# The second attention's keys and values made in earlier stages, queries alone in the projection stage

### What is the reference?

```python
x = x + tanh(g_xattn[0]) * attention_0(layernorm(x), ctx)
x = x + tanh(g_ffn[0]) * (routed_experts_0(layernorm(x)) + shared_expert_0(layernorm(x)))   # 64 experts, top 6, 96 rows each
# second attention, 16 heads of 16
q = layernorm(x) @ Wq.T + bq
k = ctx @ Wk.T + bk
v = ctx @ Wv.T + bv
x = x + tanh(g_xattn[1]) * (softmax(q @ k.T * scale) @ v) @ Wo.T
x = x + tanh(g_ffn[1]) * experts_1(layernorm(x))                                         # 8 experts, top 2
```

### What was edited?

Keys are made in `route_0`: eight matmuls a chunk stand among the router's, ScalarE adds the bias and rounds two of the three parts, GpSimd makes the two remainders. Values are made in `moe_0` during the search, stored as 17 numbers a head (16 and a one) in place of 32; the shared expert does four first layers and two second layers before the search ends, a third second layer right after it, and the rest in pieces among the experts. `project_1` keeps the queries alone, its parts in two buffers. The preset of the second router's slots moves from `attention_1` to `moe_0`. The blocks that clear the counters end without GpSimd's drain.

```diff
-    with nc.Block() as block:
+    with nc.Block(no_gpsimd_drain=True) as block:          # clear_counters
...
 def route_0(nc, m):
...
+            def store_keys(n, i, u):
+                sp.wait_ge(hi_done, n + 1)
+                apart(m, sp)
+                sp.wait_ge(mid_done, n + 1)
+                sp.wait_ge(lo_done, n + 1)
+                for c in range(PARTS):
+                    for e in range(2):
+                        dst = m.qk[1][bass.ds(n, 1)].rearrange("b (t e) c r s -> r (b t) e c s", e=2)[:, :, e, PARTS - 1 - c]
+                        sp.dma_start(dst, cut[u][c][e * P // 2:(e + 1) * P // 2, :, :]).then_inc(part_out[u], 16)
...
+                    pool.tensor_tensor(cut[u][2][:, :, :], rest[:, :, :], cut[u][1][:, :, :], ALU.subtract).then_inc(lo_done, 1)
...
+                    pool.tensor_tensor(rest[:, :, :], full[:, :, :], cut[u][0][:, :, :], ALU.subtract).then_inc(rest_done, 1)
...
+            def keys(n, u, e):
+                at_least(pe, full_done, DT * (n - 1) + e + 1)
+                for d in range(DT):
+                    last = pe.matmul(ps[:, KB + e, :], wk[:, d, e * P:(e + 1) * P], cT[u][:, d, :],
+                                     start=(d == 0), stop=(d == DT - 1))
+                last.then_inc(k_done, 1)
...
                     last.then_inc(tr_done, 1)
+                    pe.wait_ge(ctx_in[u], 16 * i + 16)
+                    keys(n, u, 0)
                     pe.wait_ge(hT_out, DT * (n + 1))
...
                     last.then_inc(l_done, 1)
+                    keys(n, u, 1)
...
 def moe_0(nc, m):
...
-    EARLY = 5
-    EVERY = 2
+    EARLY_H, EARLY_S = 4, 3
+    ORDER = (("v", 0), ("v", 1), ("h", 0), ("v", 2), ("v", 3), ("h", 1), ("v", 4), ("v", 5), ("s", 0), ("v", 6), ("v", 7),
+             ("h", 2), ("s", 1), ("h", 3))
+    PIECES = [(n, piece) for n in range(EARLY_S, B) for piece in range(0 if n >= EARLY_H else FT, 2 * CT)]
...
-            if e % EVERY or e // EVERY >= 2 * CT * (B - EARLY):
-                return None
-            return EARLY + e // EVERY // (2 * CT), e // EVERY % (2 * CT)
+            for i, piece in enumerate(PIECES):
+                if i * 5 // 3 == e:
+                    return piece
+            return None
...
+                    vt = v[n % 2][:, :, t, :].rearrange("p g (j w) -> p g j w", w=VP)[:, :, :, 0:HD]
+                    pool.tensor_tensor(vt, vt, vb[:, :].rearrange("p (g j w) -> p g j w", g=NGRP, w=HD), ALU.add).then_inc(v_biased, 1)
...
+            def values(n):
...
+                for t in range(CT):
+                    for d in range(DT):
+                        last = pe.matmul(ps[:, VB + n % 2 * 2 + t // 2, (t % 2) * D:(t % 2 + 1) * D], cT[n % 2][:, d, t * P:(t + 1) * P],
+                                         wv[:, d, :], start=(d == 0), stop=(d == DT - 1))
...
-                if r % 3 == 2:
-                    add_shared(r // 3)
+                if r == 9:
+                    add_shared(0)
             dve.wait_ge(moved, 32)
             for r in range(ROUNDS):
                 find(both[:, :], first[:, r * R8:(r + 1) * R8], 2 * ROUNDS + 2 * r)
+                if r == 8:
+                    add_shared(1)
             slots()
-            for n in range(ROUNDS // 3, B):
+            for n in range(2, B):
                 add_shared(n)
...
 def project_1(nc, m):
...
             def body(n, i, u, ahead):
...
                 if ahead:
                     statistics(n + 1, i + u, 1 - u)
-                remainders(1)
+                dve.wait_ge(hi_done, n + 1)
+                dve.wait_ge(lo_done, n)
+                dve.tensor_tensor(rest[:, :, :], full[:, :, :], part[u][0][:, :, :], ALU.subtract).then_inc(rest_done, 1)
                 if ahead:
                     normalised(n + 1)
-                for w in range(2):
...
-                last_part(1)
-                remainders(0)
-                last_part(0)
+                dve.wait_ge(mid_done, n + 1)
+                dve.tensor_tensor(part[u][2][:, :, :], rest[:, :, :], part[u][1][:, :, :], ALU.subtract).then_inc(lo_done, 1)
...
 def attention_1(nc, m):
...
-            sp.dma_start(m.slots1[0:SLOTS, :].rearrange("(p s) a -> p (s a)", p=P),
-                         spare.rearrange("p r s a -> p (r s a)")).then_inc(spare_out, 16)
...
-                    last = pe.matmul(ps[j * VW:(j + 1) * VW, O, :], va[g][:, b, j * VW:(j + 1) * VW],
+                    last = pe.matmul(ps[j * VW:j * VW + VP, O, :], va[g][:, b, j * VP:(j + 1) * VP],
                                      pr[:, (HG * b + j) % NPR, :], start=(b == 0), stop=(b == CT - 1),
                                      tile_position=(0, j * VW))
...
-    m.v = dram("v_heads", (T, H1 * VW))
+    m.v = dram("v_heads", (B, NGRP, P, CT * HG * VP))
```

More of the change, by code:

```diff
@@ L412, in _ @@
             turns(dve, body)
+H1, HD = 16, 16
+HG = 4
+NGRP = H1 // HG
+PARTS = 3
+KS = 6 * HD
+VW = 32
+VP = HD + 1
 E0, K0, F0, SF = 64, 6, 128, 512
@@ L454, in route_0 @@
         key = [sb(f"b_key{u}", [P, CT, E0]) for u in range(2)]
+        cT = [sb(f"k_cT{u}", [P, DT, S]) for u in range(2)]
+        wk = sb("k_wk", [P, DT, D])
+        kb = sb("k_kb", [P, DT])
+        full = sb("k_full", [P, DT, S])
+        rest = sb("k_rest", [P, DT, S])
+        cut = [[sb(f"k_part{u}{c}", [P, DT, S], BF16) for c in range(PARTS)] for u in range(2)]
         ps = ctx.enter_context(nc.psum_tensor("b_ps", [P, 8, 512], F32))
+        KB = 4
         w_in = sem("b_w_in")
@@ L478, in route_0 @@
         keyT_out = sem("b_keyT_out")
+        wk_in = sem("k_w_in")
+        kb_in = sem("k_b_in")
+        ctx_in = [sem(f"k_ctx_in{u}") for u in range(2)]
+        k_done = sem("k_done")
+        full_done = sem("k_full_done")
+        hi_done = sem("k_hi_done")
+        rest_done = sem("k_rest_done")
+        mid_done = sem("k_mid_done")
+        lo_done = sem("k_lo_done")
+        part_out = [sem(f"k_part_out{u}") for u in range(2)]
         block = ctx.enter_context(nc.Block())
@@ L510, in body @@
                       .then_inc(h_out[u], 16)
+                    if not (isinstance(n, int) and n in (0, B - 1)):
+                        sp.wait_ge(k_done, DT * n)
+                        load_ctx(n + 1, 1 - u)
                 if b:
@@ L528, in _, with inverse, body @@
                       allow_small_or_imprecise_dtypes=True).then_inc(keyc_made, 1)
[L529 to L533, removed]
+            def inverse(n):
+                pool.wait_ge(ve_done, n + 1)
+                pool.tensor_tensor(rstd[:, :], ve[:, :], m.minus_half[:, 0:CT], ALU.pow).then_inc(rstd_done, 1)
+            def body(a, b):
+                if a:
+                    n, i, u = a
+                    if not (isinstance(n, int) and n + 1 >= B):
+                        pool.wait_ge(h_done, CT * (n + 1))
+                        inverse(n + 1)
                     pool.wait_ge(hT_out, DT * (n + 1))
@@ L551, in body @@
                     last.then_inc(tr_done, 1)
+                    if isinstance(n, int) and n == 0:
+                        pe.wait_ge(wk_in, 16)
+                    pe.wait_ge(ctx_in[u], 16 * i + 16)
+                    keys(n, u, 0)
                     pe.wait_ge(hT_out, DT * (n + 1))
@@ L572, in _, with keys_out @@
         def _(act):
+            act.dma_start(kb[:, :], m.ins["bk"]).then_inc(kb_in, 16)
+            def keys_out(n, e):
+                act.wait_ge(k_done, DT * n + e + 1)
+                at_least(act, rest_done, n)
+                act.activation(full[:, e, :], ps[:, KB + e, :], ACT.Identity, bias=kb[:, e:e + 1]).then_inc(full_done, 1)
             def body(a, b):
@@ L580, in body @@
                         act.activation(hT[u][:, d, :], ps[:, d, :], ACT.Copy).then_inc(hT_out, 1)
+                if b:
+                    nb, ib, ub = b
+                    act.wait_ge(rest_done, nb + 1)
+                    act.activation(cut[ub][1][:, :, :], rest[:, :, :], ACT.Copy).then_inc(mid_done, 1)
+                if a:
+                    if isinstance(n, int) and n == 0:
+                        act.wait_ge(kb_in, 16)
+                    keys_out(n, 0)
                     act.wait_ge(l_done, n + 1)
@@ L585, in body @@
                                    scale=-1.0).then_inc(ex_done, 1)
+                    keys_out(n, 1)
+                    act.wait_ge(full_done, DT * (n + 1))
+                    at_least(act, part_out[u], 32 * PARTS * i)
+                    act.activation(cut[u][0][:, :, :], full[:, :, :], ACT.Copy).then_inc(hi_done, 1)
                 if b:
-                    n, i, u = b
-                    act.wait_ge(keyT_done, n + 1)
-                    act.activation(m.keyT[:, bass.ds(n * 2 * P, 2 * P)], ps[:, 3, 0:2 * P], ACT.Copy).then_inc(keyT_out, 1)
+                    act.wait_ge(keyT_done, nb + 1)
+                    act.activation(m.keyT[:, bass.ds(nb * 2 * P, 2 * P)], ps[:, 3, 0:2 * P], ACT.Copy).then_inc(keyT_out, 1)
             steps(act, body)
@@ L720, in moe_0 @@
```

(144 more changed lines are left out.)

139 lines of the change are left out of this document (39 added, 100 removed).

### What does the profiler show before the change?

How to read it: one execution, slowest core, us unless ns; L and a number is a source line. 1 busy time by engine, 2 the same in 40 slices (tenths; PEclk the granted TensorE clock), 3 DMA queues, 4 the chain that set the end, 5 groups by cost and what they waited for, 6 DMA issues and landing times. The chain is left out here.

```text
span 1893.5 us, 28365 instructions
## 1 busy us (share of the span) xinstructions
PE 1621.7 (86%) x7445; PEld 972.9 (51%) x7446; DVE 935.4 (49%) x2261; ACT 682.0 (36%) x1411; POOL 497.8 (26%) x575
## 2 busy tenths in 40 slices
PE   7998549677774875999999999839999999999998
PEld 4666436455542441333333333326666666666665
DVE  3655786600004777888887878433222222222222
ACT  2221111033332451776666666602222222222222
POOL 0001110177771112001122112242323232323232
PEclk9998559788856995999999999959999999999999
DMA  4002430077755998455554455221212121212121
GB/s 139 24 32 90 162 105 8 15 154 157 159 122 151 308 297 213 87 128 126 137 138 125 123 135 139 92 87 21 35 29 35 29 35 29 35 29 35 29 35 27
DMA packets 167615, 182.52 MB, mean 96 GB/s; under 512 B 30977, under 2 KB 143393, under 8 KB 166401
## 3 DMA queue, kind: packets, MB, share of 16 engines
q1 hardware_dynamic: 140642, 147.78, 27.6%
q0 software_dynamic: 25920, 33.60, 10.7%
q10 hardware_dynamic: 992, 0.40, 0.1%
HBM read 113.97 MB, written 66.13 MB: 95 GB/s over the span
## 5 line engine op out<-in xcount | busy, mean ns | idle before, releaser
L2251 PE MATMUL d_ps<-W,d_xT 128*128 x1136 | 369.6, 469 | 1.2 <-ACT d_xT L2303 1.2
L1916 DVE TENSOR_REDUCE t_nm<-t_ps 128x1 f32<-128x512 f32 x512 | 317.4, 683 | 33.5 <-PE t_ps L1671 31.4
L1843 ACT ACTIVATE t_pr<-t_ps 128x512 f32<-128x512 f32 x512 | 269.6, 603 | 123.7 <-PE t_ps L1714 122.4
L2342 DVE SCALAR_TENSOR_TENSOR d_a<-d_th,d_ps 128x352 f32<-128x352 f32 x142 | 74.1, 522 | 437.1 <-ACT d_th L2312 333.1
L2251 PEld LDWEIGHTS d_ps<-W,d_xT 128*128 128x128 f32 x1136 | 206.4, 192 | 116.2 <-issue 27.2
L1671 PE MATMUL t_ps<-W 96*128 96x512 bf16 x512 | 203.1, 399 | 48.1 <-DVE t_nm L1916 24.6
L2290 PE MATMUL d_ps<-W,d_bT 128*128 (+1 forms) x852 | 209.6, 388 | 0.7 <-DVE d_bT L2358 0.7
L1714 PE MATMUL t_ps<-W 108*128 108x512 bf16 x512 | 193.9, 383 | 4.8 <-DVE f_x L1942 1.8
L2290 PEld LDWEIGHTS d_ps<-W,d_bT 128*128 128x128 f32 (+1 forms) x852 | 150.6, 190 | 39.2 <-issue 24.5
L2205 POOL DMA_INDIRECT d_xg<-rows,d_idx x71 | 69.9, 984 | 380.7 <-DMA d_idx<-slots 309.2
L1723 PE MATMUL t_ps<-t_pr,t_va 128*32 128x512 f32 x1024 | 136.4, 605 | 0.1
(11 more groups left out here) (239 smaller groups left out, 2323.7 us busy)
## 6 DMA issues: line engine op xcount, KB each, us to landing
e_w<-in_w SPq DMA_DIRECT2D x128, 128.0 KB, 2.8
qk<-p_part SPq DMA_DIRECT2D x96, 128.0 KB, 3.3
W<-qk SPq DMA_DIRECT2D x64, 192.0 KB, 3.6
acc<-b_zero SPq DMA_DIRECT2D x8, 1024.0 KB, 10.6
p_acc<-acc SPq DMA_DIRECT2D x16, 512.0 KB, 5.9
v_heads<-p_v SPq DMA_DIRECT2D x8, 1024.0 KB, 5.3
W<-qk SPq DMA_DIRECT2D x64, 128.0 KB, 3.9
t_va<-v_heads SPq DMA_DIRECT2D x32, 256.0 KB, 4.7
```

The lines of the kernel that those rows point to most:

```text
L1843: act.activation(pr[:, x % NPR, :], ps[:, p_bank(s, j), :], ACT.Exp, scale=float(HD) ** -0.5)\
L1916: dve.tensor_reduce(nm[u][:, x:x + 1], ps[:, turn(g, x), :], AX.X, ALU.max, negate=True)\
L2251: last = pe.matmul(ps[:, HB + 2 * half + w, 0:HH], xT[u][:, d, :], m.W[:, bass.ds(off + ((w * DT + d) * H2 + half * HH), HH)], start=(d == ...
L2342: dve.scalar_tensor_tensor(a[:, half, :], th[:, half, :], 1.0, ps[:, HB + 2 * half, 0:HH], ALU.add, ALU.mult)\
```

### What were the times without the change?

| | |
|---|---|
| median of 3 runs | 1892.34 us (1889.66 to 1892.6) |
| profiled execution, its time / its span | 1895.45 us / 1893.5 us |
| TensorE busy | 1621.7 us (86%) |
| VectorE busy | 935.4 us (49%) |
| ScalarE busy | 682.0 us (36%) |
| GpSimd busy | 497.8 us (26%) |
| bytes moved by DMA | 182.52 MB |

### What happened to the run time?

The kernel now needs 0.91% less time.

The changed kernel takes 1873.12 us (median of 4, 1872.22 to 1875.34) against 1891.0 us (median of 4, 1888.23 to 1892.6) for the kernel before on the same chip. The ratio is 0.9909, with a 95% interval of 0.9892 to 0.9926: faster by about 18 us. The profiled spans are 1873.6 and 1893.5 us.

The account below looks back on a forecast made before the run. Limits were taken stage by stage: VectorE and TensorE in the router, TensorE in the search, gathers and scatters among experts, a serial loop in projections. 10 - 6 + 4 - 18 - 4 = -14 us gave 1878 us, 8 in 10 between 1850 and 1902.

Parts of the forecast that it names:

- Projections, 18 us less forecast: Projection stage: transfers fill it, over half the bytes leave, and with a shorter store queue it loses about 18 us.
- a serial loop of the queries: Projection stage: normalising through remainder in series, about 13 us a chunk against 15, becomes the limit instead of transfers.
- the matmuls were put at 4.7 us a chunk: Projection loop: query matmuls counted as 4.7 us of the about 13 us a chunk.
- the way forecast for a slower kernel: Router clock stays at 0.50, keys costing about 30 us, and falls to it in projections: 1910 us; slower 0.24.
- Router, 10 us more forecast: Router: keys' matmuls partly fill TensorE's waits, clock rises to 1.00, TensorE and VectorE about equal per chunk; about 10 us more.
- a clock that stays low, the main danger named: Router: clock stays at 0.50, so the keys cost about 30 us there; part of the 1910 us slower case.
- Search, 6 us less forecast: Search for rows: later addition gives VectorE about 12 us back, but values keep TensorE full nearly to the end; 6 off.
- Experts, 4 us more forecast: Experts: one more shared chunk goes among them, their gathers and scatters setting the pace; 4 us more.
- Attention's start and the counter clearing, 4 us less forecast: Attention's start without the slot filling, and cheaper counter clearing: about 4 us less together.

### Why was the prediction right, and where only its sum was?

The forecast was 1878 us, between 1850 and 1902, and 1873.1 was measured. The main cause of the gain is the one it named: the projection stage was held by its transfers. Taking the keys and values out of it removed 18 MB, and it became 19.8 us shorter (125.9 to 106.1). With 18 MB of other transfers put back, and none of the work, the stage took 128.4 us and the kernel 1894.5, about the time of the kernel before (1892.5). Whether the bytes or the number of the transfers count was not told apart. Three further terms nearly cancel: a wait in the search and a drain gave back 12.2 and 6.9 us, and the router took 24.5.

- *Projections, 18 us less forecast, 19.8 measured.* The step was that the transfers give way to a serial loop of the queries of about 13 us a chunk; it is 12.7, against 14.6 before. Inside the loop a term was off: the matmuls were put at 4.7 us a chunk, which is eight times the mean of 592 ns. That was a misreading: matmuls overlap, and the 28.8 us of the group are 3.6 a chunk. In the kernel after they take 6.3, with the granted clock at 0.62 in place of 0.89 and TensorE busy for 9.0 us in 15 in place of 13.3. That part of the way forecast for a slower kernel did come; in return normalising, transposes and copies overlap and take 3.5 us (661.24 to 663.67 for the first two, 1.09 for the copies) where 4.6 were put.
- *Router, 10 us more forecast, 24.5 measured.* This step failed. The forecast priced the keys' matmuls on TensorE against VectorE's time per chunk and took GpSimd's two new subtractions as free, since GpSimd was idle. The clock did rise, from 0.50 to 0.77, and the logits' matmuls fell from 425 to 296 ns each, so a clock that stays low, the main danger named, is not what cost the time. But VectorE, which sets the pace there, is held by GpSimd: a copy of 24 numbers took 1062 ns on average instead of 194, and the normalising 703 instead of 408. Adding up the six VectorE groups that became longer (normalising 9.5, the copy 6.9, choosing 2.3, the keys of the search 1.7, the sum of weights 1.4, the biased scores 1.0) gives 22.8 us; VectorE's way through the stage grew by 20.1 (111.8 us against 91.7), as it waits less elsewhere. The other 4.4 us are at the stage's end, where the search waits at the barrier for 6.9 us in place of 2.5 while the last key parts are being stored; the forecast had no term for that, and no run tested it. With the subtractions cut to 16 of 512 columns the copy took 181 ns, the search began 15.7 us earlier and the kernel took 1854.6 us. With half of the keys' matmuls left out the search began at 299.4 us, against 299.5 with all of them.
- *Search, 6 us less forecast, 12.2 measured.* The wait was read rightly: VectorE stood for 13.6 us at its first addition, and stands for 1.1 now. The forecast took half of it off again because TensorE, full with the values, would end the search; TensorE was full, but VectorE did not wait for it at the search's end: there TensorE waited 1.1 us for VectorE's result. With the additions alone moved in the kernel before, its search fell from 92.5 to 84.2 us and the kernel to 1881.4.
- *Experts, 4 us more forecast, 1.1 less measured.* The twelve further pieces of the shared expert fit between the transfers, at a TensorE clock of 0.77 to 1.00 up to 575 us, where it was 0.50 from 530 us on before. The 1.1 us themselves are within the spread: this stretch took 203.3 and 199.7 us in two traces with the experts of before, and 197.4 to 202.2 in five with those of after. No trace shows the 4 us more.
- *Attention's start and the counter clearing, 4 us less forecast, 10.7 measured.* The drain alone is 6.9 of it: put back, it brought the gap between the experts and the projections from 16.4 to 23.2 us. The attention's 3.8 us were not tested; the smaller values and the slot filling that left its start are both candidates, and part of it may be spread (539.9 and 537.6 us in two traces with the attention of before, 532.3 to 536.1 in five with that of after).

So the sum was near for the right main reason, but with an error of 14 us in the router against 20 us the other way (6 in the search, 5 in the experts, 7 in the drain and the attention, 2 in the projections). That these nearly cancel is luck.

The Trainium skill, "SBUF — State Buffer", section "Who interferes with whom", says that GpSimd shares a port pair with VectorE, and that a VectorE copy or tensor_scalar in a two-port mode, or an operation with two inputs in SBUF, is fully blocked while GpSimd holds it. By that rule a blocked copy cannot end before the GpSimd instruction does; the trace agrees, 242.44 against 242.40 us, though the profile does not name the copy's mode. The same section of the Trainium skill says that a reduction never contends on trn2; the trace agrees in the one case that it has: the reduction of the weights that began at 201.01 us, inside a subtraction that GpSimd ran from 200.91 to 203.03, took 420 ns like the others.

### What carries over to other kernels?

Before work is given to an idle engine, ask whether it holds up the engine that sets the pace: here 4.4 us of GpSimd a chunk cost VectorE 2 to 3 us a chunk. The stage with a DMA share of 1.0 became shorter here by the transfers that left it, not by the work; count them and look for the loop that stands behind them. And look for the first long wait of the pacing engine after a stage begins: moving four additions, with nothing else changed, was worth 11 us, 8 of them in that stage.

### What did the runs show of the hardware?

GpSimd's drain at the end of one block, after the experts' indirect transfers, cost 6.8 us (23.2 against 16.4), although the experts' stage had already waited for all of them.

The granted clock went both ways with the same change: in the router up from 0.50 to 0.77 with TensorE busy for 10.6 in place of 9.0 us in 15, in the projections down from 0.89 to 0.62 with 9.0 in place of 13.3. A matmul of 128 x 512 took 592 ns on average in the projections before and 928 after.
